# Order of weight chunks, refills, rows and scatters between attention and experts in an adaLN mixture-of-experts layer

## The chip, the cores and the metric

The kernel runs on one core of one Trainium2 chip. The metric is the time of the whole program on the device in microseconds (us). The core has five engines with instruction streams of their own: TensorE (PE: matmuls and transposes), VectorE (DVE), ScalarE (ACT), GpSimd (POOL, which here also issues the indirect DMAs) and SyncE (SP, which issues most of the plain DMAs). They wait for each other through semaphores. Each works its stream strictly in order, so a wait holds up all that stands behind it.

## The reference

```python
mod = (_silu(L0_c) @ L0_wmod).reshape(L0_c.shape[0], 6, 1, -1)
sa, ca, ga, sb, cb, gb = (mod[:, 0], mod[:, 1], mod[:, 2], mod[:, 3], mod[:, 4], mod[:, 5])
...
h = _layernorm(x, axis=-1) * (1 + ca) + sa
x = x + ga * _L0_attn_ref(h, ...)      # linear attention without softmax, group norm, projection
h = _layernorm(x, axis=-1) * (1 + cb) + sb
x = x + gb * _L0_ffn_ref(h, ...)
...
# _L0_ffn_ref: tokens choose two of 8 experts
logits = x @ gate_w.T
routing_weights, selected = phi_routing(logits)
wte = jnp.zeros((T, E), x.dtype).at[jnp.arange(T)[:, None], selected].add(routing_weights)
for e in range(E):
    h = jax.nn.silu(x @ w1[e].T) * (x @ w3[e].T)
    out = out + wte[:, e:e + 1] * (h @ w2[e].T)
```

There are 8 batches of 512 tokens, width 256, 8 experts, hidden width 1024, all in float32.

## The kernel before

**Attention part.** One step per batch. Each engine's `step(i, q)` works on several batches at once: the projections of batch i+1, the attention of batch i, second norm, gate logits and transposes of batch i-1, routing of batch i-2. The steps from 2 to 5 (B-3) run in a loop; the last ones (i = B-1, B and B+1, with B = 8) are written out, and they are the stretch of this text. `routed` on VectorE computes for each token its two slots (rows of the buffer `xg` in HBM, which has one region for each expert), and `scatter` on GpSimd issues 8 indirect DMAs per batch, each of 128 rows, into these slots. Batch B-2 takes its rows from the tile `h_mid`, batch B-1 from `kv`.

**Weights.** Products keep float32 precision by splitting each operand in a high and a low part. The weights of an expert come as 8 chunks of 128x768 (`load_chunk`, L314) in the tile `raw`; `high_weights` (L721, ScalarE) writes the high part to `whi` and `low_weights` (L1023, VectorE) the rest to `wlo`, in that order for each chunk. Only when VectorE is through with a chunk (semaphore `wp_l`) may the next expert's chunk be loaded into its place: `refill` on SyncE for expert 1, and on ScalarE for those after it. Expert 0's chunks are loaded near the kernel's start and prepared in the last steps of the attention part, in places written out by hand: `high_chunks` in ScalarE's `step`, `low_chunk(n)` in VectorE's `last_steps`. All chunk loads count on one semaphore `raw_ld`, and ScalarE waits for all 8 loads of an expert before it takes its first chunk.

**Experts.** For each expert, blocks of 512 rows (and tails of 128). SyncE loads a block's rows (`load_rows`, L386); TensorE's `turn(g)` (L595) transposes them; ScalarE and VectorE split them (`turned`, L797 and L1134). `up` (L611) makes the 8 slices f of the hidden layer, each 12 matmuls; ScalarE applies Silu (L828), VectorE multiplies (L1165), ScalarE and VectorE split the product (L807, L1154). There are two result buffers for the slices, so slice f needs VectorE's product of slice f-2. Then comes `turn(g + 1)`, the transposes of the *next* block, and then `down` (L623), 96 matmuls. VectorE's `gated` (L1182) multiplies the result by gates that GpSimd gathers (L1298 loads `meta`, L1305 gathers `gbr`), and GpSimd adds the rows to the output (L1318). For each expert `pad` (L323) writes a block of empty rows behind its last used slot.

**Who waits for what around the change.** The rows of block 0 need the scatters of the batches up to B-3 (the branch `short < 1`, taken here); the rows of all later blocks need every scatter. `turn(0)` needs for its second half also the base counts of the last `routed` (`rp_l`). The second norm of a batch on ScalarE (L707) needs GpSimd's `roots` (L1238, L1240, L1244), VectorE scales and shifts its result (L1040, L1045), TensorE transposes it (L579), ScalarE copies it (L785), TensorE makes the logits (L466), VectorE finds the two best and the mask, TensorE the ranks (L521), and VectorE's `routed` the slots. `keep_busy(n)` (L452) is n matmuls of 128x512 whose result nobody uses.

## Time and profile before

| | |
|---|---|
| time, median of 3 runs | 817.01 us (815.37 to 817.12) |
| the profiled execution, its time | 816.89 us |
| its span in the profile | 815.2 us |
| PE busy | 782.2 us (96%) |
| DVE busy | 456.6 us (56%) |
| ACT busy | 323.5 us (40%) |
| POOL busy | 310.8 us (38%) |
| instructions | 13340 |
| one DMA of rows, of a pad, of a weight chunk | 512, 532 and 384 KB |

The page's shares are a mean over two stages, the attention part up to some 205 us and the experts from 214 us on. An edit in the written-out steps between them can only be read in timelines of this stretch. In timelines, times count from the start of the span, a row joins equal instructions that follow each other, and the square brackets give how long the engine stood before the row and what ended that. In the chain of waits each piece is what the next one waited for. PEclk is TensorE's granted clock as a share of 2.4 GHz.

### The profile page before, as it was taken

The page shows a single profiled execution, that of the slowest core. Times are in us where ns is not written, and L with a number is a line of the kernel's source. Part 1 is how long each engine was busy: PE and PEld are TensorE (multiplying, and loading weights), DVE is VectorE, ACT ScalarE, POOL GpSimd, SP SyncE. Part 2 cuts the span into 40 slices and gives each one's busy share as a digit, 9 for nine tenths or more (in the row PEclk, how much of TensorE's full clock was granted, in tenths as well). Part 3 has the DMA queues.
Part 4 walks back from the last instruction along what each step waited for, and adds up shares of the span by engine and source line. Part 5 has one row for each costly group of instructions (what it writes and reads, how often), then busy time and mean ns, then how long its engine had stood idle before and what let it go on. Part 6 is the DMA issues. An engine that isn't in the chain of part 4 may idle for free.

```text
span 815.2 us, 13340 instructions
## 1 busy us (share of the span) xinstructions
PE 782.2 (96%) x4483; PEld 667.1 (82%) x4483; DVE 456.6 (56%) x1093; ACT 323.5 (40%) x529; POOL 310.8 (38%) x318
## 2 busy tenths in 40 slices
PE   5999999998889999999999999999999999999995
PEld 3778878877678889898988889898989889897985
DVE  4767889877764446535553743474365446434351
ACT  3454454533362344424442632353263334423240
POOL 2222566557744253243325043404325052243323
PEclk9999999998999999999999999999999999999998
DMA  9501322223867246153713443354237132232212
GB/s 362 192 20 46 101 99 99 99 99 126 267 157 187 51 72 180 35 107 74 193 35 72 129 109 74 73 162 99 48 80 203 37 50 45 36 60 54 48 33 24
DMA packets 44682, 82.25 MB, mean 101 GB/s; under 512 B 5778, under 2 KB 28634, under 8 KB 44354
## 3 DMA queue, kind: packets, MB, share of 16 engines
q0 software_dynamic: 16576, 26.30, 17.0%
q1 hardware_dynamic: 21124, 36.20, 13.6%
q10 hardware_dynamic: 6912, 18.88, 7.8%
q8 instruction: 37, 0.61, 0.3%
q14 instruction: 33, 0.27, 0.1%
HBM read 55.65 MB, written 26.10 MB: 100 GB/s over the span
## 4 chain that ended last, share of the span: by engine, by line
PE 80%; DVE 7%; POOL 4%; issue 4%; DMA 1%; ACT 1%; DVEq 0%; SPq 0%; ACTq 0%; POOLq 0%
PE ps L611 41%; PE ps L623 22%; PE ps L506 4%; POOL xg L1258 3%; PE ps L595 2%; PE ps L647 2%; PE ps L559 2%; PE ps L496 1%; DVE st L882 1%; PE ps L478 1%; PE ps L551 1%; DMA rows<-xg 1%; PE ps L466 1%; PE ps L662 1%; DVE X L1050 1%
## 5 line engine op out<-in xcount | busy, mean ns | idle before, releaser
L1318 POOL DMA_INDIRECT out<-ysb,rowid x67 | 106.9, 1596 | 312.7 <-DVE ysb L1182 276.1
L611 PE MATMUL ps<-xhi,whi 128*128 128x512 f32 x512 | 161.0, 395 | 0.9 <-DVE hf L1165 0.9
L611 PE MATMUL ps<-xlo,whi 128*128 128x512 f32 x512 | 160.9, 395 | 0.2 <-DVE xlo L1134 0.2
L611 PE MATMUL ps<-xhi,wlo 128*128 128x512 f32 x512 | 161.0, 395 | 0.0
L828 ACT ACTIVATE sg<-ps 128x512 f32<-128x512 f32 x128 | 76.6, 598 | 208.3 <-PE ps L611 208.3
L1165 DVE TENSOR_TENSOR hf<-ps,sg 128x512 f32<-128x512 f32 x128 | 88.5, 691 | 116.6 <-ACT sg L828 116.6
L623 PE MATMUL ps<-whi,hhi 128*128 128x256 f32 x512 | 144.7, 283 | 0.0
L623 PE MATMUL ps<-wlo,hhi 128*128 128x256 f32 x512 | 143.5, 280 | 0.0
L623 PE MATMUL ps<-whi,hlo 128*128 128x256 f32 x512 | 143.5, 280 | 0.0
L1154 DVE TENSOR_TENSOR hlo<-hf,hhi 128x512 fp32r<-128x512 f32 x128 | 88.6, 692 | 69.9 <-ACT hhi L807 69.9
L611 PEld LDWEIGHTS ps<-xlo,whi 128*128 128x128 f32 x512 | 96.0, 188 | 24.1 <-DVE xlo L1134 0.6
L611 PEld LDWEIGHTS ps<-xhi,wlo 128*128 128x128 f32 x512 | 96.1, 188 | 23.2
L611 PEld LDWEIGHTS ps<-xhi,whi 128*128 128x128 f32 x512 | 94.9, 188 | 23.9 <-DVE hf L1165 1.4
L807 ACT ACTIVATE hhi<-hf 128x512 fp32r<-128x512 f32 x128 | 81.0, 633 | 77.5 <-DVE hf L1165 76.7
L623 PEld LDWEIGHTS ps<-whi,hlo 128*128 128x128 f32 x512 | 96.5, 188 | 0.0
L623 PEld LDWEIGHTS ps<-whi,hhi 128*128 128x128 f32 x512 | 96.4, 188 | 0.0
L623 PEld LDWEIGHTS ps<-wlo,hhi 128*128 128x128 f32 x512 | 96.2, 188 | 0.0
L1305 POOL DMA_INDIRECT gbr<-gbscr,meta x67 | 70.8, 1057 | 37.3 <-issue 20.6
L1182 DVE SCALAR_TENSOR_TENSOR ysb<-ps,meta,gbr 128x256 f32<-128x256 f32 x67 | 31.5, 482 | 85.0 <-PE ps L623 77.9
L1258 POOL DMA_INDIRECT xg<-h,slot x48 | 48.6, 1013 | 40.6 <-DVE h L1016 27.0
L1023 DVE TENSOR_TENSOR wlo<-raw,whi 128x768 fp32r<-128x768 f32 x64 | 60.8, 954 | 4.0 <-ACT whi L721 3.0
L721 ACT ACTIVATE whi<-raw 128x768 fp32r<-128x768 f32 x64 | 52.3, 842 | 24.1 <-DVE wlo L1023 21.3
(183 smaller groups left out, 935.3 us busy)
## 6 DMA issues: line engine op xcount, KB each, us to landing
raw<-we ACTq DMA_DIRECT2D x48, 384.0 KB, 4.2
rows<-xg SPq DMA_DIRECT2D x20, 512.0 KB, 3.9
raw<-we SPq DMA_DIRECT2D x16, 384.0 KB, 5.6
xg<-padt SPq DMA_DIRECT2D x8, 532.0 KB, 7.5
out<-X SPq DMA_DIRECT2D x8, 512.0 KB
modb<-modscr SPq DMA_DIRECT2D x8, 384.0 KB, 4.1
X<-x SPq DMA_DIRECT2D x1, 2560.0 KB, 17.4
X<-x SPq DMA_DIRECT2D x3, 512.0 KB, 10.8
```

The source lines that it names most:

```text
L506: mm = pe.matmul(ps[(0, 1, 4, 5)[j]][:, :], h_[:, k, j * P:(j + 1) * P], w[:, k, D:3 * D], start=(n == 0 and k == 0), stop=(n == 2 and k = ...
L611: mm = pe.matmul(ps[f % 2 * 2 + n_][:, :], a[:, at:at + P], b_[:, k, :], start=(k == 0 and a is hi and b_ is xhi), stop=(k == KH - 1 and b ...
L623: mm = pe.matmul(ps[4 + t][:, 0:D], a[:, f, t * P:(t + 1) * P], b_[:, at:at + D], start=(f == 0 and a is hhi and b_ is hi), stop=(f == NF ...
L721: act.activation(whi[dst][:, bass.ds(chunk * WC, WC)], raw[:, bass.ds(chunk * WC, WC)], ACT.Copy)\
L807: act.activation(hhi[:, f, :], hf[:, f % 2, :], ACT.Copy).then_inc(hi_r, 1)
L828: act.activation(sg[:, f % 2, :], ps[f % 2 * 2][:, :], ACT.Silu).then_inc(sg_r, 1)
L1023: return dve.tensor_tensor(wlo[dst][:, bass.ds(chunk * WC, WC)], raw[:, bass.ds(chunk * WC, WC)], whi[dst][:, bass.ds(chunk * WC, WC)].bit ...
L1154: dve.tensor_tensor(hlo[:, f, :], hf[:, f % 2, :], hhi[:, f, :].bitcast(F32), ALU.subtract)\
L1165: dve.tensor_tensor(hf[:, f % 2, :], ps[f % 2 * 2 + 1][:, :], sg[:, f % 2, :], ALU.mult)\
L1258: pool.indirect_dma_start(xg, bass.IndirectOffsetOnAxis(ap=slots(b, q)[:, n:n + 1], axis=0), routed_rows(b, q)[:, n % NJ, :], None)\
L1305: pool.indirect_dma_start(gbr[:, t, :], None, gbscr, bass.IndirectOffsetOnAxis(ap=meta[:, t, E + 1:E + 2].bitcast(I32), axis=0))\
L1318: pool.indirect_dma_start(out, bass.IndirectOffsetOnAxis(ap=rowid[:, t:t + 1], axis=0), ysb[:, t, :], None, bounds_check=B * S - 1, oob_is ...
```

## The change

It does these things, all in the stretch between the two parts:

- Chunk loads count on two semaphores, one for chunks 0 to 3 and one for 4 to 7; ScalarE waits for each half before its first chunk.
- ScalarE: expert 0's chunks 1 to 7 are all made behind the second norm of batch B-2 (before: 1 and 2 there, 3 to 7 a step later).
- VectorE: chunks 0 to 3 before the shift of batch B-1, chunk 4 between mask and `routed` of batch B-1, chunks 5 to 7 behind the table (before: 0; 1; 2 to 4; 5; then 6 and 7).
- TensorE: filler matmuls 12, 22, 3, 6, 3, 8 (before 12, 18, 0, 10, 4, 10 and 2 more behind the last ranks); expert 0's up matmuls wait chunk by chunk for `wp_l`.
- SyncE: refills 0 to 3 ahead of the first rows, the fifth behind them, the last three behind the pad of expert 0 (before: 2, 4, 2); for expert 0 the rows of block 1 go before the pad of expert 1.
- GpSimd: the first of batch B-3's 8 scatters is issued before the last `roots`.

```diff
-        raw_ld = sem("raw_ld")
+        raw_ld = [sem(f"raw_ld{n}") for n in range(2)]
...
-                          we[bass.ds(e, 1), :, n * WC:(n + 1) * WC].rearrange("o p n -> (o p) n")).then_inc(raw_ld, 16)
+                          we[bass.ds(e, 1), :, n * WC:(n + 1) * WC].rearrange("o p n -> (o p) n")).then_inc(raw_ld[n // NCHH], 16)
...
-            refill(0, 2)
+            refill(0, 4)
...
-            refill(2, NCH - 2)
+            refill(4, 5)
...
-            refill(NCH - 2, NCH)
+            refill(5, NCH)
...
-                if more:
-                    pad(sp, e + 1)
                 full = again + 1
-                with sp.If(again > 0):
-                    with sp.Fori(1, full) as k:
-                        load_rows(e * CAP + k * BLK, g0 + k)
+                if e:
+                    pad(sp, e + 1) if more else None
+                    with sp.If(again > 0):
+                        with sp.Fori(1, full) as k:
+                            load_rows(e * CAP + k * BLK, g0 + k)
+                else:
+                    with sp.If(again > 0):
+                        load_rows(BLK, 1)
+                    pad(sp, 1)
+                    with sp.If(again > 1):
+                        with sp.Fori(2, full) as k:
+                            load_rows(k * BLK, k)
...
                 if not cur and not prv and old:
-                    keep_busy(10)
+                    keep_busy(8)
                     ranks()
-                    keep_busy(2)
...
                 if cur and not nxt:
-                    keep_busy(18)
+                    keep_busy(22)
                 if prv and not cur:
-                    keep_busy(10)
+                    keep_busy(6)
...
+                if cur and not nxt:
+                    keep_busy(3)
                 if prv and not cur:
-                    keep_busy(4)
+                    keep_busy(3)
                     ranks()
...
+            def chunk_of(at):
+
+                return (at + P - 1) // WC
...
-                hold(pe, wp_l, (e + 1) * NCH if e else UPC)
+                if e:
+                    hold(pe, wp_l, (e + 1) * NCH)
...
                     for f in range(NF):
+                        if first and not e:
+                            pe.wait_ge(wp_l, chunk_of(2 * KH * F - F + f * P) + 1)
                         up(g, f)
...
-                act.wait_ge(raw_ld, 16 * NCH)
                 for n in chunks:
+                    if n % NCHH == 0:
+                        act.wait_ge(raw_ld[n // NCHH], 16 * NCHH)
                     high_weights(0, n)
...
-                    high_chunks((1, 2))
+                    high_chunks(range(1, NCH))
...
-                    high_chunks((3, 4, 5, 6, 7))
...
-                    if n == 0:
-                        hold(act, raw_ld, (e + 2) * (16 * NCH))
+                    if n % NCHH == 0:
+                        hold(act, raw_ld[n // NCHH], (e + 2) * (16 * NCHH))
...
-                low_chunk(0)
+                for n in range(4):
+                    low_chunk(n)
                 shift_rows(B - 1, 0, scale_rows(B - 1, 0))
                 keep_logits(B - 2)
                 two_best(B - 2)
                 routing(B - 2)
-                low_chunk(1)
                 routed(B - 2, 0)
-                for n in range(2, 5):
-                    low_chunk(n)
                 keep_logits(B - 1)
                 two_best(B - 1)
                 routing(B - 1)
-                low_chunk(5)
+                low_chunk(4)
                 routed(B - 1, 1)
...
-            for n in range(6, NCH):
+            for n in range(5, NCH):
                 low_chunk(n)
...
                     scatter(i - 3, 1 - q, SPLIT)
+                    scatter(i - 2, q, 0, 1)
                     roots(i, None, i + 4)
-                    scatter(i - 2, q)
+                    scatter(i - 2, q, 1)
```

## Rows read from the trace of the kernel before

**Rows 1.** Waits of TensorE from 214 us on: us in total, times, longest us

```profile
PE ps L595 <- DMA rows<-xg: 1.6, 1, 1.6
```

**Rows 2.** The chain that ended last, in order of time: start us, us, what

```profile
205.83 1.75 POOL xg L1258
...
227.44 4.25 DMA xg<-kv,slot_last
233.77 6.71 DMA rows<-xg
240.61 1.07 PE ps L595 x8
...
253.08 22.54 PE ps L611 x96
```

**Rows 3.** Timeline of TensorE: start us, us, engine, line, operation, tiles, count, [idle before]

```profile
191.40 1.09 PE L579 MATMUL ps<-C,h_mid 128*128 128x128 f32 x8 [1.98 <-DVE h_mid L1045]
...
196.12 4.61 PE L452 MATMUL ps<-hTh,wqh 128*128 128x512 f32 x10
200.53 1.19 PE L579 MATMUL ps<-C,kv 128*128 128x128 f32 x8
...
202.49 0.51 PE L521 MATMUL ps<-mk,trib 128*128 128x8 bf16 x14
...
211.60 1.91 PE L595 MATMUL ps<-C,rows 128*128 128x128 f32 x8
...
214.69 0.74 PE L611 MATMUL ps<-xhi,whi 128*128 128x512 f32 x2
...
227.56 0.73 PE L611 MATMUL ps<-xhi,whi 128*128 128x512 f32 x2 [0.95 <-DVE hf L1165]
```

**Rows 4.** The timeline of ScalarE, same columns

```profile
192.10 1.08 ACT L785 ACTIVATE hT<-ps 128x512 f32<-128x512 f32 x2 [6.43 <-PE ps L579]
...
202.43 3.78 ACT L721 ACTIVATE whi<-raw 128x768 fp32r<-128x768 f32 x5
...
224.46 0.85 ACT L721 ACTIVATE whi<-raw 128x768 fp32r<-128x768 f32 x1 [2.81 <-DMA raw<-we]
```

**Rows 5.** The timeline of VectorE, same columns

```profile
195.17 1.23 DVE L1040 TENSOR_TENSOR kv<-kv,modb 128x1024 f32<-128x1024 f32 x1 [2.95 <-ACT kv L707]
...
200.26 0.19 DVE L993 TENSOR_TENSOR mk<-oh 128x32 bf16<-128x32 f32 x1
...
203.13 0.22 DVE L1001 TENSOR_TENSOR eu<-ex,un 128x64 f32<-128x64 f32 x1 [1.82 <-PE ps L521]
...
204.93 2.69 DVE L1023 TENSOR_TENSOR wlo<-raw,whi 128x768 fp32r<-128x768 f32 x3
...
219.39 0.68 DVE L1165 TENSOR_TENSOR hf<-ps,sg 128x512 f32<-128x512 f32 x1
```

**Rows 6.** The timeline of GpSimd, same columns

```profile
189.26 0.92 POOL L1238 TENSOR_SCALAR ve<-mv 128x4 f32<-128x4 f32 x1 [1.76 <-DVE nm L890]
...
192.43 0.20 POOL L1244 TENSOR_TENSOR nm<-nm,rs 128x4 f32<-128x4 f32 x1 [0.18 <-POOL rs L1240]
...
202.60 0.96 POOL L1258 DMA_INDIRECT xg<-h,slot  x1 [0.31 <-issue]
```

**Rows 7.** Stretches: start:end, length, busy us of each engine, PEclk, DMA share, GB/s

```profile
196.00:201.00 5.00, 5.00 (x15) 3.93 (x15) 4.79 (x28) 0.00 (x0) 4.08 (x4) 0.52 0.32 111
...
211.00:215.00 4.00, 4.00 (x14) 2.98 (x14) 2.47 (x16) 1.49 (x4) 3.09 (x4) 0.57 1.02 402
```

**Rows 8.** The timeline of SyncE's DMA issues, same columns

```profile
206.06 0.38 SPq L386 DMA_DIRECT2D rows<-xg  x1
...
232.50 0.59 SPq L323 DMA_DIRECT2D xg<-padt  x1
```

**Rows 9.** The load of the first rows (issued at 206.06), stretch 205 to 209

```profile
DMA to landing us min/median/max: 3.9/3.9/3.9
```

**Rows 10.** The timeline of VectorE at the end of block 0 of expert 0

```profile
250.75 0.48 DVE L1182 SCALAR_TENSOR_TENSOR ysb<-ps,meta,gbr 128x256 f32<-128x256 f32 x1 [5.76 <-DMA gbr<-gbscr,meta]
```

More of the change, by code:

```diff
@@ L36 @@
 WC = 3 * KH * F // NCH
-UPC = -(-2 * KH * F // WC)
+NCHH = NCH // 2
 EPS = 1e-5
```

## The prediction

> **What bounds the kernel.** I read three views in this order. The waits of TensorE from 214 us on come first: behind the attention part TensorE waits for hardly anything, and its longest wait is one of 1.6 us for a DMA [rows 1]. So the experts' stretch is TensorE's own work, and only what comes before its second block of rows can be shortened. The chain that ended last then shows how it enters this stretch: from 205 to 228 us it is no compute engine but GpSimd's scatters, then their landing, the rows of the second block (issued 233.77, landed 240.48), and TensorE from 240.61 on [rows 2]; from there it is TensorE to the end. Third come the timelines of the engines between 184 and 257 us, to see which of two paths into that point at 240.61 is later:
> - path U, TensorE's: the first block's rows, its transposes at 211.60, the up matmuls of eight slices f from 214.69 [rows 3]. The next block's 96 up matmuls took 22.54 us, 2.8 a slice [rows 2]. Here they took until 238.8: 24.1, that is 22.5, plus 1.1 in front of slice 4 (which starts at 227.56 after TensorE had stood 0.95 for a product of VectorE) [rows 3], plus 0.5 of starting gaps in slice 0.
> - path R, the rows': routing of batch B-2, 16 scatters, landing, rows.
> R ends 1.7 us behind U. A change must shorten both.
>
> **Part 1, ScalarE's chunks 1 to 7 right behind the second norm of B-2.** The five copies that ran in 3.78 us from 202.43 move behind two others into the 6.43 us in which ScalarE stood idle before it copied h2T at 192.10 [rows 4]; 2.6 us of cover stay: cost nothing. At their old place they hid behind VectorE, so this alone gives nothing, but it lets VectorE's halves of the chunks go early. The two halves of the load signal change nothing here: the loads are from the kernel's start.
>
> **Part 2, VectorE's chunks 0 to 3 before the shift of B-1.** A train of three took 2.69 us, one 0.95, a pitch of 0.87 [rows 5], so four take 3.56. At this place VectorE had one chunk (0.95) and then waited 2.95 until 195.17 for ScalarE's norm [rows 5]: 3.9 us. Cover that stays: 0.35 us. But GpSimd's last root step (192.43, two operands in SBUF) [rows 6], on which this norm waits, now meets such a chunk. What the rows show: the scatter that started at 205.83, inside the train from 204.93, took 1.75 us, the undisturbed one at 202.60 took 0.96 [rows 2, 5, 6]; 0.79 more, about until the train's third chunk started. So GpSimd waits up to one pitch, and gets in between two chunks. The root step would be free at 193.0 and done at 193.2, the norm 0.3 us late: cost 0.3 (bounds 0, and 2.1, the rest of the train, if GpSimd gets in only behind the whole train).
> A rule of the Trainium skill (SBUF — State Buffer, Who interferes with whom) says that a VectorE instruction with two SBUF inputs holds up a GpSimd instruction that reads SBUF, which fits the root step. It also infers that such a tensor_tensor doesn't hold up the making of descriptors; the 1.75 us of the scatter speak against that. By the page no scatter would be stretched and path R would be 2.5 us shorter; by the row it is not. The forecast needs neither, since U is later than R in both.
>
> **Part 3, TensorE's fillers: 10 fewer around B-2 and B-1.** The ten filler matmuls at 196.12 ran at 1.2 GHz (4.61 us; the granted clock over 196 to 201 was 0.52) [rows 3, 7], after an idle time of 1.98 us before 191.40 [rows 3]. They delayed the transposes of B-1 to 200.53, although VectorE had the rows ready by 197.66 (two steps of 1.23 from 195.17) [rows 3, 5]. Now 22 fill up the idle time before 191.40, 3 follow, and 6 stand before the transposes, which start at 197.95. The ranks of B-2 then wait for VectorE's mask (200.45, now 200.75) [rows 5] and no longer for PE, which came to them at 202.49 [rows 3]: 1.7 us earlier. Should the clock fall all the same, six fillers take 2.8 us (6 by 0.46) from 196.1 and the ranks come at 201.4: 0.6 of the 1.7 is lost.
>
> **Part 4, VectorE: chunks 1 to 5 no longer between the routing steps.** The step that waits for the ranks starts at 203.13-1.7 = 201.4, and the first scatter 2.70 us behind it, at 204.1 instead of 205.83 [rows 2, 5]. For batch B-1, VectorE finishes B-2 1.9 us later (203.3), needs 2.8 for its mask as for B-2's (197.66 to 200.45), one chunk of 0.87, and 0.9 to the base counts that the transposes wait for: 207.8, which is before the rows of part 5, so no bound. What is late next is the first rows (part 5). Three chunks instead of two stand before VectorE's first product: 0.87 more against a slack of 0.7 (product done 219.39+0.68 = 220.1, slice 2 due at 214.69+0.5+5.6 = 220.8) [rows 3, 5]; cost 0.1.
>
> **Part 5, GpSimd: one scatter of B-3 before the last roots.** It goes in front of the root step of 189.26, where GpSimd had been idle for 1.76 us, and a scatter with its gap takes 1.27; the root step (0.92 us for four elements a partition) stood behind VectorE's two-operand instruction in any case: cost 0 (bound 0.3) [rows 6]. Seven are left; the last starts a pitch of 1.27 earlier, less the 0.3 of part 2 and 0.3 for a chunk it meets: 201.9 instead of 202.60 [rows 6]. SyncE issued the first rows 3.46 us later [rows 6, 8], so now at 205.4; they land 3.9 us later [rows 9], at 209.3, and the up matmuls start 3.09 us after the transposes (211.60 to 214.69) [rows 3], at 212.4. TensorE is idle for some 3 us before, since the ranks of B-1 now end at 206.5; the clock was 0.57 over 211 to 215 in a like place [rows 7]. Now the slow time can reach into the up matmuls: 0 to 1.1 us, I take 0.5.
> The four refills move from 206 to 192; they land before 202. The fifth waits for chunk 4 (206.9), and behind it on SyncE stands only the pad of expert 0: nobody waits for that before 229.
>
> **Part 6, the second half of the load signal.** ScalarE waited 2.81 us for all eight refills, of which the last two go out only behind VectorE's last chunks, before expert 1's first chunk at 224.46 [rows 4]; VectorE's product and so slice 4 stood behind it: 1.1 us [rows 3]. With a signal for chunks 0 to 3, long there, this is gone. Late next would be the wait before chunk 4, which comes after the up matmuls.
>
> **Part 7, TensorE's waits by slice, SyncE's rows before the pad.** Slices 0 to 5 need five chunks and 6, 7 six; they are there by 216: cost 0. The rows of block 1 were issued 1.3 us behind the pad [rows 2, 8] and took 6.71 us against 3.9 for the first rows [rows 2, 9]. Now they go first.
>
> **The sum.** U: 212.4 + 0.5 (clock) + 22.5 + 0.5 + 0.1 = 236.0. R: the 16 scatters and the last one's landing took 25.9 us, from 205.83 to 227.44+4.25 = 231.7 [rows 2]; from 204.1 they are landed at 230.0, rows issued 0.7 later (before, 0.8 to the pad and 1.3 from there to the rows, 0.6 of it the pad's own) [rows 2, 8], landed 3.9 to 6.7 after that: 234.6 to 237.4, I take 4.5 and get 235.2. So U is the later one: transposes at 236.1 instead of 240.61, 4.5 us gained (1.8 start, 1.0 stall, 1.7 rows). Behind it only TensorE's work follows, and the profiled execution (816.9 us, span 815.2; within 0.02% of the median 817.01) becomes **812.4 us**.
>
> **Rivals.**
> A: GpSimd waits for whole trains of chunks (the 2.1 of part 2, again 2 in the train of three at 215). First rows and routing 2 us later, R at 238.6: gain 2, 814.9. For it: 1.75 us could be read so; against it: the scatter ended while the last chunk of the train was running. 0.13.
> B: the rows of block 1 are slow without the pad too, since GpSimd's meta load, expert 1's refills and the pad right behind share the engines. 6.7 us and 0.3 of a later start: 237.7, gain 3: 813.9. 0.13.
> C: what is gained is given back one block later, and the time stays within 0.2%. VectorE stood for 5.76 us for the gathered gates until 250.75 [rows 10], and its product for block 1 can only be done 5.0 us after that (four such steps, three chunks, the product). TensorE now wants this product at 236.1+12.5 (240.61 to 253.08, [rows 2]) +5.6 = 254.2, so the gates must be there by 249.2. The gates' chain (meta load, four gathers) starts with the scatters' landing, 1.7 earlier, and I take 0.5 more off since the pad no longer goes ahead of the meta load: 248.5. Slack 0.7. If the gates come 1.4 to 4.4 us later than they did (252.1 to 255.1), the time is 815.3 to 818.3.
> D, slower: the same place, with the pad of expert 1 now behind the rows of block 1 and the rows of expert 1 waiting for it, so that both fall on the gathers. From gates at 253.7 on, more is lost than gained; with a wait twice as long as the 5.76, so at 256.5, the stall is 7.3 and the time 819.7. Against it: rows and a pad of over 500 KB each went beside these gathers before, too. 0.04.
> That the change doesn't do what it says is unlikely, since each wait that goes is in the trace.
>
> **How the numbers follow.** The forecast has 0.62, its own range 811.2 (no clock loss, rows at 234.6) to 813.4. A 0.13, B 0.13, C 0.08, D 0.04. The range 811.0 to 815.4 takes in A and B and leaves out C, D and a little on each side. 0.2% is 1.6 us, what a measurement of this kernel can tell from no change. Faster 0.88, same 0.08, slower 0.04.
>
> **What would show it.** After: transposes of B-1 near 198; first scatter of B-2 near 204; first up matmul near 212.4; no stall at slice 4; ScalarE's first refill copy without a DMA wait; rows of block 1 issued before the pad and landed by 236; TensorE's transposes of block 1 near 236 without a DMA wait; VectorE's gate wait ending by 249. Wrong if the norm of B-1 starts at 195 (A), if TensorE waits for rows (B) or stands at slice 2 of block 1 (C, D).

## The result and the profile after

| | before | after |
|---|---|---|
| time, median of 6 runs | 816.24 us (814.66 to 817.58) | 812.00 us (811.47 to 812.45) |
| profiled execution: its time, its span | 816.89, 815.2 us | 811.64, 809.9 us |
| busy PE, DVE, ACT, POOL | 782.2, 456.6, 323.5, 310.8 us | 777.5, 456.5, 323.3, 309.1 us |

The ratio of the times is 0.9935 (95% interval 0.9917 to 0.9952): the change saves 0.65%, where 0.55% was forecast (4.5 of 816.9 us). The two profiled spans differ by 5.3 us. TensorE reaches the transposes of block 1 6.4 us earlier, and behind them it needs 1.1 us more. Both numbers are read in the rows below. (Lines of the kernel after stand up to 15 lines lower; L607 is now `turn`, L624 `up`, L636 `down`, L1271 `scatter`.)

The timeline of TensorE after, beside [rows 3]:

```profile
191.43 1.10 PE L585 MATMUL ps<-C,h_mid 128*128 128x128 f32 x8 [1.05 <-DVE h_mid L1060]
...
197.85 1.09 PE L585 MATMUL ps<-C,kv 128*128 128x128 f32 x8 [1.08 <-DVE kv L1060]
...
200.75 0.51 PE L528 MATMUL ps<-mk,trib 128*128 128x8 bf16 x14 [1.10 <-DVE mk L1008]
...
208.17 1.78 PE L607 MATMUL ps<-C,rows 128*128 128x128 f32 x8 [1.54 <-DMA rows<-xg]
...
211.13 1.04 PE L624 MATMUL ps<-xhi,whi 128*128 128x512 f32 x2
...
234.23 1.03 PE L607 MATMUL ps<-C,rows 128*128 128x128 f32 x8
...
252.92 0.73 PE L624 MATMUL ps<-xhi,whi 128*128 128x512 f32 x2 [0.61 <-DVE hf L1178]
```

The transposes of B-1 start at 197.85 (before 200.53), the ranks of B-2 at 200.75 (202.49), the transposes of block 0 at 208.17 (211.60), its up matmuls at 211.13 (214.69), the transposes of block 1 at 234.23 (240.61), and no bracket stands there: the wait for the rows and the one in front of slice 4 are gone. A new wait stands at 252.92, slice 2 of block 1, for VectorE's product.

The chain that ended last, beside [rows 2]. It no longer goes through the rows of block 1 but through the meta load and the gathers of the gates:

```profile
204.09 0.96 POOL xg L1271
...
224.36 3.46 DMA xg<-kv,slot_last
...
228.53 4.89 DMA meta<-xg
...
234.26 1.00 POOL gbr L1319
...
238.49 6.95 DMA gbr<-gbscr,meta
...
252.17 0.70 DVE hf L1178
...
252.92 7.27 PE ps L624 x30
```

ScalarE, VectorE, GpSimd and SyncE after, beside [rows 4], [rows 5], [rows 6] and [rows 8]:

```profile
184.14 5.24 ACT L736 ACTIVATE whi<-raw 128x768 fp32r<-128x768 f32 x7
192.13 1.09 ACT L801 ACTIVATE hT<-ps 128x512 f32<-128x512 f32 x2 [2.75 <-PE ps L585]
193.20 2.08 ACT L722 ACTIVATE kv<-X,nm,rs 128x256 f32<-128x256 f32 x4
...
218.26 0.84 ACT L736 ACTIVATE whi<-raw 128x768 fp32r<-128x768 f32 x1
...
251.54 0.60 ACT L843 ACTIVATE sg<-ps 128x512 f32<-128x512 f32 x1 [3.39 <-issue]
```

```profile
191.29 3.56 DVE L1038 TENSOR_TENSOR wlo<-raw,whi 128x768 fp32r<-128x768 f32 x4
195.31 1.23 DVE L1055 TENSOR_TENSOR kv<-kv,modb 128x1024 f32<-128x1024 f32 x1 [0.47 <-ACT kv L722]
...
216.53 0.68 DVE L1178 TENSOR_TENSOR hf<-ps,sg 128x512 f32<-128x512 f32 x1
...
245.47 0.48 DVE L1195 SCALAR_TENSOR_TENSOR ysb<-ps,meta,gbr 128x256 f32<-128x256 f32 x1 [5.89 <-DMA gbr<-gbscr,meta]
```

```profile
192.45 0.71 POOL L1257 TENSOR_TENSOR nm<-nm,rs 128x4 f32<-128x4 f32 x1 [0.18 <-POOL rs L1253]
...
201.59 0.96 POOL L1271 DMA_INDIRECT xg<-h,slot  x1 [0.30 <-issue]
204.09 0.96 POOL L1271 DMA_INDIRECT xg<-h_mid,slot_last  x1 [1.55 <-DVE h_mid L1031]
...
214.40 1.31 POOL L1271 DMA_INDIRECT xg<-kv,slot_last  x1 [0.30 <-issue]
```

```profile
192.27 2.94 SPq L314 DMA_DIRECT2D raw<-we  x4
204.20 0.38 SPq L386 DMA_DIRECT2D rows<-xg  x1
...
228.23 0.39 SPq L386 DMA_DIRECT2D rows<-xg  x1
229.41 0.59 SPq L323 DMA_DIRECT2D xg<-padt  x1
```

ScalarE makes seven chunks in 5.24 us and still stands idle for 2.75 (6.43 before); its first chunk for expert 1 at 218.26 waits for no DMA (2.81 before). VectorE's train of four ends 0.47 us before the shift can start. GpSimd's root step at 192.45, 0.20 long before, takes 0.71.

TensorE's granted clock over three stretches after, beside [rows 7] (the clock is the third number from the right):

```profile
206.00:208.00 2.00, 0.51 (x14) 0.41 (x14) 1.93 (x12) 1.07 (x2) 1.46 (x2) 1.00 0.91 323
208.00:212.00 4.00, 3.83 (x13) 2.99 (x14) 1.75 (x9) 1.08 (x2) 3.01 (x4) 0.57 0.87 279
212.00:214.00 2.00, 2.00 (x9) 1.43 (x8) 1.76 (x10) 0.00 (x0) 1.70 (x2) 1.00 0.84 285
```

In this execution it no longer falls between 194 and 202 (before, 0.50 over 194 to 198), but it is at 0.57 on the mean of 208 to 212, after TensorE had stood 1.54 us before 208.17. Another execution of the same kernel ("after again" below) had it at 0.77 over 202 to 206 and at 0.50 over 206 to 208, so already before that wait.

The fillers don't hold the clock every time. Nine of the profiles in this text are of kernels with the new fillers around batches B-2 and B-1. In six of them the clock stood at 1.00 until 202; in three (e5, e7, e10) it fell between 194 and 198 and stayed at 0.50 until past 206. In all five profiles with the old fillers it was at 0.50 to 0.60 over 194 to 198. The stretch in e7, columns as in [rows 7]:

```profile
198.00:206.00 8.00, 8.00 (x45) 7.09 (x44) 7.52 (x41) 5.00 (x8) 5.01 (x5) 0.50 0.40 118
```

### The profile page after: what moved, and what is told of

Read it like the earlier page. It is cut to its first block, busy times and chain, and to the rows that moved or that the text cites. A ratio compares the mean times of both kernels' runs of the same rounds, so it can differ in the third digit from the quotient of the medians.

```text
span 809.9 us, 13345 instructions
## 1 busy us (share of the span) xinstructions
PE 777.5 (96%) x4481; PEld 663.7 (82%) x4481; DVE 456.5 (56%) x1093; ACT 323.3 (40%) x529; POOL 309.1 (38%) x318
## 4 chain that ended last, share of the span: by engine, by line
PE 78%; DVE 8%; issue 4%; POOL 4%; DMA 2%; ACT 1%; DVEq 0%; ACTq 0%; POOLq 0%
PE ps L624 41%; PE ps L636 20%; PE ps L513 4%; POOL xg L1271 2%; PE ps L660 2%; PE ps L607 2%; PE ps L565 2%; PE ps L503 1%; DVE st L897 1%; PE ps L485 1%; DMA gbr<-gbscr,meta 1%; PE ps L557 1%; PE ps L675 1%; DVE X L1065 1%; PE ps L492 1%
## 5 line engine op out<-in xcount | busy, mean ns | idle before, releaser
L624 PE MATMUL ps<-xhi,whi 128*128 128x512 f32 x512 | 161.5, 396 | 0.6 <-DVE hf L1178 0.6
L624 PE MATMUL ps<-xhi,wlo 128*128 128x512 f32 x512 | 161.2, 396 | 0.0
L624 PE MATMUL ps<-xlo,whi 128*128 128x512 f32 x512 | 161.1, 395 | 0.0
L636 PE MATMUL ps<-whi,hhi 128*128 128x256 f32 x512 | 144.9, 283 | 0.0
L636 PE MATMUL ps<-whi,hlo 128*128 128x256 f32 x512 | 143.7, 281 | 0.0
L636 PE MATMUL ps<-wlo,hhi 128*128 128x256 f32 x512 | 143.7, 281 | 0.0
L624 PEld LDWEIGHTS ps<-xlo,whi 128*128 128x128 f32 x512 | 96.1, 188 | 23.7 <-DVE xlo L1147 0.3
L624 PEld LDWEIGHTS ps<-xhi,wlo 128*128 128x128 f32 x512 | 96.2, 188 | 23.2
L624 PEld LDWEIGHTS ps<-xhi,whi 128*128 128x128 f32 x512 | 95.1, 188 | 23.7 <-DVE hf L1178 1.1
L636 PEld LDWEIGHTS ps<-whi,hlo 128*128 128x128 f32 x512 | 96.5, 189 | 0.0
L636 PEld LDWEIGHTS ps<-whi,hhi 128*128 128x128 f32 x512 | 96.5, 188 | 0.0
L636 PEld LDWEIGHTS ps<-wlo,hhi 128*128 128x128 f32 x512 | 96.3, 188 | 0.0
L1271 POOL DMA_INDIRECT xg<-h,slot x48 | 48.7, 1014 | 40.2 <-DVE h L1031 27.0
```

What stands on the lines that cost most here:

```text
L624: mm = pe.matmul(ps[f % 2 * 2 + n_][:, :], a[:, at:at + P], b_[:, k, :], start=(k == 0 and a is hi and b_ is xhi), stop=(k == KH - 1 and b ...
L636: mm = pe.matmul(ps[4 + t][:, 0:D], a[:, f, t * P:(t + 1) * P], b_[:, at:at + D], start=(f == 0 and a is hhi and b_ is hi), stop=(f == NF ...
L1271: pool.indirect_dma_start(xg, bass.IndirectOffsetOnAxis(ap=slots(b, q)[:, n:n + 1], axis=0), routed_rows(b, q)[:, n % NJ, :], None)\
```

## The experiments

My theory was that TensorE enters the transposes of block 1 with the later of two paths, its own (U) and that of the rows (R), and that from then on nothing else binds. After the result a second part was added to it: a third path, from the gathered gates to VectorE's first product of block 1, is the new limit. The rivals: each stall that is removed is saved by itself; or the whole gain comes from one part. Kernels were made from both sides, the kernel before with single edits and the changed kernel with single parts undone. One part was not undone alone: TensorE's waits for `wp_l` chunk by chunk. With the one wait for six chunks of before, the up matmuls could only start when the sixth was done, near 214.9 (the first of VectorE's train of three from 213.92), and not at 211.13; so the late chunks 5 to 7 need this edit. That is an estimate from the rows, not a run.

This table has what the rows of all profiles show, in us: start of the transposes of block 0, of its up matmuls, of the transposes of block 1; gates there; VectorE's product done; and the span behind the start of the transposes of block 1 ("rest"). "Ratio" is that of the time to the kernel before on the same occasion; its 95% interval reaches some 0.0015 to 0.0026 to either side, 1.2 to 2.1 us.

| kernel | median | ratio | span | block 0 | up | block 1 | gates | product | rest |
|---|---|---|---|---|---|---|---|---|---|
| before | 816.24 | 1 | 815.2 | 211.60 | 214.69 | 240.61 | 250.75 | 258.15 | 574.6 |
| after | 812.00 | 0.9935 | 809.9 | 208.17 | 211.13 | 234.23 | 245.47 | 252.86 | 575.7 |
| after again | 811.57 | 0.9935 | 809.6 | 208.14 | 211.28 | 234.34 | 245.19 | 252.64 | 575.3 |
| e1 | 817.18 | 0.9987 | 815.5 | 213.13 | 216.22 | 240.68 | 249.60 | 257.45 | 574.8 |
| e2 | 815.29 | 0.9982 | 813.4 | 211.51 | 214.59 | 238.76 | 247.93 | 255.52 | 574.6 |
| e3 | 814.42 | 0.9962 | 812.8 | 211.81 | 214.89 | 237.86 | 247.94 | 255.35 | 574.9 |
| e4 | 813.56 | 0.9951 | 811.8 | 210.15 | 212.77 | 235.88 | 247.33 | 254.75 | 575.9 |
| e5 | 813.72 | 0.9959 | 813.2 | 208.51 | 211.62 | 236.94 | 246.01 | 255.19 | 576.3 |
| e6 | 812.69 | 0.9948 | 810.9 | 208.43 | 211.57 | 236.15 | 245.76 | 253.18 | 574.7 |
| e7 | 813.22 | 0.9953 | 811.1 | 209.57 | 212.72 | 235.68 | 246.69 | 254.09 | 575.4 |
| e8 | 811.69 | 0.9941 | 809.1 | 208.17 | 211.31 | 234.37 | 244.78 | 251.03 | 574.7 |
| e9 | 813.00 | 0.9949 | 812.1 | 210.48 | 213.63 | 237.34 | 244.22 | 253.97 | 574.8 |
| e10 | 812.40 | 0.9939 | 811.2 | 210.84 | 213.05 | 236.18 | 246.83 | 254.25 | 575.0 |
| e11 | 810.39 | 0.9922 | 809.9 | 209.08 | 212.16 | 235.35 | 246.36 | 252.09 | 574.5 |

The medians were taken on different occasions; the kernel before had 816.24 with "after", 817.58 with e1 to e4, 817.07 with e5, e7, e8 and e11, and 817.02 with "after again", e6, e9 and e10. So ratios compare better than medians, except within one occasion; a difference under 1 us is not worth reading in either. Starts in the trace are sharper, but each is of one execution, and whole profiles are shifted by up to 1 us already at 190.

### The kernel before with single edits

**e1, the load signal in two halves alone.**

```diff
-        raw_ld = sem("raw_ld")
+        raw_ld = [sem(f"raw_ld{n}") for n in range(2)]
...
+                    if n % NCHH == 0:
+                        hold(act, raw_ld[n // NCHH], (e + 2) * (16 * NCHH))
```

> The kernel before, with the load signal in two halves alone. Theory (TensorE enters the transposes of block 1 with the later of two paths: its own up matmuls, U, and the rows of block 1, R; here R is later by 1.7 us): U gets 1.1 us shorter, TensorE's wait for the rows grows from 1.6 to about 2.7 us, the transposes of block 1 stay at 240.6 and the time stays within 0.3 us of the kernel before. Rival (each stall that is removed is saved): the time falls by 1.1 us.

```profile
240.68 1.07 PE L596 MATMUL ps<-C,rows 128*128 128x128 f32 x8 [1.34 <-DMA rows<-xg]
```

Ratio to the kernel before 0.9987 (0.9970 to 1.0003). In this execution the first up matmul was 1.5 us late (216.22), yet the transposes of block 1 came at 240.68 with a wait of 1.34 for the rows. The stall in front of slice 4 is gone, and TensorE still stands there for the rows, so this point was not moved by it: the theory of two paths holds in the trace, "each stall is saved" doesn't. The times don't tell the two apart: no gain would be 1, the 1.1 us of the rival 0.9987, and the interval holds both.

**e2, rows of block 1 ahead of the pad alone.**

```diff
-                if more:
-                    pad(sp, e + 1)
...
+                else:
+                    with sp.If(again > 0):
+                        load_rows(BLK, 1)
+                    pad(sp, 1)
...
```

> The kernel before, with the rows of block 1 ahead of the pad of expert 1 alone. Theory: the rows are issued 1.4 us earlier and land in 3.8 to 4.5 instead of 6.7 us, at about 237; U (238.9) is now the later path, and the transposes of block 1 come at 238.9, 1.7 us earlier. The chain from the gates to VectorE's first product of block 1 (gates at 250.4, product 7.4 us later at 257.8) is then due at 257.0 and gives back about 0.8: the time falls by 0.9. Rival (the rows take 6.7 us because of the other transfers, not the pad): rows at 239.1, time down by at most 1.4 at the transposes. Second rival (the gates have the slack that I gave them): the time falls by the whole 1.7.

The transposes of block 1, then GpSimd's meta load and first gather, then VectorE's first gated step:

```profile
238.76 1.03 PE L602 MATMUL ps<-C,rows 128*128 128x128 f32 x8
```

```profile
232.34 0.84 POOL L1305 DMA_DIRECT2D meta<-xg  x1 [4.04 <-DMA xg<-kv,slot_last]
236.81 1.00 POOL L1312 DMA_INDIRECT gbr<-gbscr,meta  x1 [3.64 <-DMA meta<-xg]
```

```profile
247.93 0.48 DVE L1189 SCALAR_TENSOR_TENSOR ysb<-ps,meta,gbr 128x256 f32<-128x256 f32 x1 [3.82 <-DMA gbr<-gbscr,meta]
```

Ratio 0.9982 (0.9966 to 0.9997). The transposes come at 238.76 without a wait, as expected (238.9). But nothing is given back (rest 574.6): the gates came at 247.9 and not at 250.4. In the kernel before GpSimd had stood 6.09 us for the small meta load, here it stands 3.64. Whether the order of pad and rows does that is not shown. Over all profiles this wait is 4.9, 5.1 and 6.1 us with the pad ahead (e5, e1, before) and 3.6 to 5.7 in the eleven with the rows ahead (4.89 in the changed kernel); from the issue of the meta load to the gates it takes 16.9, 16.2 and 18.3 us against 15.6 to 17.1. So the late gates of the kernel before, 18.3, are the odd ones, and I had compared with them. The ratio, 1.5 us give or take 1.3, doesn't tell the 0.9 of the theory from the 1.7 of the second rival; the rows speak for the rival.

**e3, both.**

> The kernel before with both edits. Theory of two paths: the transposes of block 1 come at 237.7, 2.8 to 2.9 us earlier, more than the sum of the two single gains. Theory of the gates (they are tied to the scatters' end, which neither edit moves): the product is done at 257.8 where TensorE wants it at 255.8, so TensorE stands there for about 2 us and the time falls by only 0.9, as with the rows alone. Rival (gates have slack): it falls by 2.8.

```profile
237.86 1.04 PE L603 MATMUL ps<-C,rows 128*128 128x128 f32 x8
```

Ratio 0.9962 (0.9945 to 0.9979). At the transposes of block 1, the parts of 1.1 and 1.7 us were seen as 0 and 1.85 alone and as 2.75 together: the signal is worth 0.9 as soon as the rows are out of its way. The ratios alone (1.1, 1.5 and 3.1 us, each give or take 1.3 or more) couldn't show this. The expectation that the gates would take back 2 us was wrong: they came at 247.94, as in e2, and the product at 255.35 was early enough.

### The changed kernel with single parts undone

**e4, the filler matmuls of before.**

```diff
-                    keep_busy(8)
+                    keep_busy(10)
                     ranks()
+                    keep_busy(2)
...
-                    keep_busy(22)
+                    keep_busy(18)
...
-                    keep_busy(6)
+                    keep_busy(10)
...
-                if cur and not nxt:
-                    keep_busy(3)
                 if prv and not cur:
-                    keep_busy(3)
+                    keep_busy(4)
                     ranks()
```

> The changed kernel with the filler matmuls of before (12, 18, 0, 10, 4, 10 and 2). Theory: the clock falls again or ten fillers stand before the transposes of B-1; the ranks of B-2 and its scatters come 0.5 to 1.7 us later. U doesn't hang on that (first rows wait for batch B-3): transposes of block 1 still near 234.2, since the rows of block 1 land before (232 + 1.7). But the gates come later by as much, and TensorE's stall at slice 2 of block 1 grows from 0.6 to between 1.1 and 2.3: the time rises by 0.5 to 1.7 us against the changed kernel, all of it in that stall. Rival (fillers don't matter now): no difference.

```profile
210.94 0.66 PE L606 MATMUL ps<-C,rows 128*128 128x128 f32 x4 [0.19 <-DVE base L1022]
...
235.88 1.04 PE L606 MATMUL ps<-C,rows 128*128 128x128 f32 x8
...
254.80 0.73 PE L623 MATMUL ps<-xhi,whi 128*128 128x512 f32 x2 [0.82 <-DVE hf L1177]
```

The time is 1.3 us above the changed kernel by the ratios (1.6 to 2.0 by the medians), as expected. But the first half of the expectation was wrong: the transposes of block 1 came at 235.88 and not at 234.2. A late B-2 makes VectorE late for B-1 too. In TensorE's stream the ranks of B-1 stand ahead of the transposes of block 0; they ran at 209.24 (206.13 in the changed kernel), and so the transposes started at 210.15 instead of 208.17, the second half waiting 0.19 for the base counts besides (the bracket at 210.94). So U does hang on the fillers, through B-1, and nearly all of the loss is there: the wait for the gates' chain, 0.82, is only 0.2 longer than the 0.61 of the changed kernel.

**e5, the pad again ahead of the rows of block 1.**

> The changed kernel with the pad of expert 1 again ahead of the rows of block 1. Theory: the rows land at 235.5 to 236.5 instead of 232.1, so TensorE waits for them and its transposes of block 1 come 1.4 to 2.3 us later than 234.2; the gates come 2.5 us later too (the meta load and gathers have the pad ahead of them again), so VectorE's first product of block 1 is done near 255.5 instead of 252.9 and sets the time: 2.6 us above the changed kernel. Rival (gates don't matter): 1.4 to 2.3 above it.

```profile
236.94 1.75 PE L600 MATMUL ps<-C,rows 128*128 128x128 f32 x8 [2.11 <-DMA rows<-xg]
```

```profile
234.83 1.00 POOL L1312 DMA_INDIRECT gbr<-gbscr,meta  x1 [4.85 <-DMA meta<-xg]
```

The wait for the rows is back, with 2.11 us. The time rose by 1.7 to 2.2 (813.72), which fits 1.4 to 2.3 from the rows better than the 2.6 by the gates; these came only 0.5 later than in the changed kernel, and GpSimd's wait for the meta load was as long as there (4.85 against 4.89), although the pad went ahead. In this execution TensorE's clock was at 0.57 over 237 to 241, behind that wait, and transposes and down matmuls took 13.9 instead of 12.2 us; its own time (814.88) was the highest of its nine runs.

**e6, one load signal.**

> The changed kernel with one load signal again. Theory: ScalarE's first chunk for expert 1 waits for the refills issued last (near 217), until 221.5; its Silu of slice 2 and VectorE's product come late, and slice 4 of block 0 starts 1.2 to 1.6 us late. The transposes of block 1 come 1.2 to 1.6 us later, but the wait of 0.6 us for the gates' chain in block 1 disappears, since that chain doesn't hang on it: 0.6 to 1.0 us above the changed kernel. Rival (costs simply add up): 1.2 to 1.6 above it.

```profile
221.69 0.85 ACT L736 ACTIVATE whi<-raw 128x768 fp32r<-128x768 f32 x1 [2.92 <-DMA raw<-we]
```

```profile
224.87 0.70 PE L624 MATMUL ps<-xhi,whi 128*128 128x512 f32 x2 [1.27 <-DVE hf L1177]
...
236.15 1.04 PE L607 MATMUL ps<-C,rows 128*128 128x128 f32 x8
```

ScalarE's wait for the last refill (2.92 us) and TensorE's in front of slice 4 (1.27) are back, the wait in slice 2 of block 1 is gone (rest 574.7), and the median is 1.1 above "after again". That is the expected pattern; the size is between the two theories' ranges, so only the rows decide. All four runs (812.64 to 813.23) lie above the four of "after again" (811.23 to 812.45), on the same occasion.

**e7, the chunk order of before** on ScalarE and VectorE, with SyncE's refills 2, 4, 2.

```diff
-            refill(0, 4)
+            refill(0, 2)
...
-            refill(4, 5)
+            refill(2, NCH - 2)
...
-                    high_chunks(range(1, NCH))
+                    high_chunks((1, 2))
...
+                    high_chunks((3, 4, 5, 6, 7))
...
-                for n in range(4):
-                    low_chunk(n)
+                low_chunk(0)
...
+                low_chunk(1)
                 routed(B - 2, 0)
+                for n in range(2, 5):
+                    low_chunk(n)
...
-                low_chunk(4)
+                low_chunk(5)
...
```

> The changed kernel with the chunk order of before on ScalarE and VectorE, and SyncE's refills 2, 4, 2 to match. Theory: B-2's scatters start as early as now (204.1), but chunks 1 to 4 stand before B-1's mask again: base counts at about 210.5, transposes of block 0 end 1.5 us later, up matmuls start at 212.8 instead of 211.1; transposes of block 1 near 235.8. VectorE's trains of chunks stretch more scatters (1 to 1.3 us in sum), the gates come as much later and the product is done near 254.0: the time 1 to 1.7 us above the changed kernel. Rival (the chunk order only matters through the scatters' start): no difference.

```profile
201.21 0.96 POOL L1274 DMA_INDIRECT xg<-h,slot  x1 [0.30 <-issue]
204.06 1.75 POOL L1274 DMA_INDIRECT xg<-h_mid,slot_last  x1 [1.89 <-DVE h_mid L1032]
```

```profile
201.22 0.33 SPq L314 DMA_DIRECT2D raw<-we  x1
205.41 0.38 SPq L386 DMA_DIRECT2D rows<-xg  x1
```

The time is 1.2 to 1.6 us above the changed kernel, the product was done at 254.09, and the scatters of B-2 and B-1 were stretched by 2.7 us in all against 1.3 in the changed kernel, as expected. The up matmuls came at 212.72, also as expected, but not for the expected reason: the base counts were there by 210.34, in time for the second half of the transposes. These had started 1.4 late, at 209.57, and waited for the rows (0.34), so that number was met by luck. The cause stands in SyncE's rows, and I had not expected it: the last scatter of B-3 was issued at 201.21, as early as in the changed kernel, but the first rows went out 4.2 us later, at 205.41. In the changed kernel that took 2.6 (201.59 to 204.20), in the kernel before 3.46. The kernel before has the same refill in its own trace too (334 ns to issue, at 201.3):

```profile
L314 SPq DMA_DIRECT2D raw<-we x1: 334/334/334, 201.3 to 201.3; - x1
```

In both slow cases a refill of 384 KB was issued at 201.2 to 201.3, in the middle of these scatters; in the changed kernel all four early refills go out by 195. The other profiles agree. In all five with a refill there (before, e1, e2, e3, e7) SyncE issued the rows 3.4 to 4.2 us after the last scatter started, in all nine without it 2.6 to 2.8.

**e9, all scatters of B-3 behind the last roots.**

> The changed kernel with all eight scatters of B-3 behind the last roots. Theory: the first rows are issued 1.27 us later (a scatter with its gap), the transposes of block 0 come at 209.4 instead of 208.2, the transposes of block 1 1.0 to 1.3 us later; B-2's scatters start at 204.1 as now, so the gates stay, and the wait of 0.6 in block 1 is eaten up: 0.4 to 0.7 us above the changed kernel. Rival (the early scatter delays the roots, so taking it away gains 0.1 to 0.3 at the norm of B-1): the norm starts earlier than 193.2 and the time falls.

```profile
206.28 0.38 SPq L386 DMA_DIRECT2D rows<-xg  x1
```

The time is 1.4 us above "after again" (1.1 by the ratios), against 0.4 to 0.7 expected; all four runs lie above its four. This execution was 0.7 us late already at GpSimd's roots; with that off, the first rows are issued 1.4 us and the transposes of block 1 2.3 us later, and the wait in block 1 is gone (rest 574.8). Some 0.6 of the 2.3 are TensorE's clock, which stood at 0.50 over 206 to 214: the up matmuls of block 0 took 23.7 us instead of 23.1. The norm did not come earlier, so the early scatter costs nothing at the roots.

### The gates' path, and the clock

**e8, VectorE's chunks 4 to 7 of expert 1 before its wait for the gates** (block 0 of expert 0 only).

```diff
+                    if first and more and not e:
+                        for t in range(NT):
+                            prepare(NF // 2 + t)
                     for t in range(NT):
-                        if first and more:
+                        if first and more and e:
                             prepare(NF // 2 + t)
                         gated(g, t, t0 + t, NT)
```

> The changed kernel, and in block 0 of expert 0 VectorE makes expert 1's chunks 4 to 7 before it waits for the gates, not between the four gated steps. Theory (the chain gates, VectorE's chunks 5 to 7, ScalarE's refills, its Silu, VectorE's product sets the start of slice 2 of block 1): ScalarE is through with its refills before 243, its Silu runs when TensorE has slice 0, and the product is bound by the gates only through four gated steps (245.5 + 1.7 + 0.7 = 247.9), long before it is due at 252.3. TensorE's wait of 0.6 us in slice 2 goes: 0.6 to 0.7 us less than the changed kernel. Rival (that wait hangs on the gates' landing itself): no difference.

```profile
244.78 1.27 DVE L1198 SCALAR_TENSOR_TENSOR ysb<-ps,meta,gbr 128x256 f32<-128x256 f32 x3 [1.86 <-DMA gbr<-gbscr,meta]
246.71 0.48 DVE L1198 SCALAR_TENSOR_TENSOR ysb<-ps,meta,gbr 128x256 f32<-128x256 f32 x1 [0.67 <-PE ps L636]
250.34 0.69 DVE L1178 TENSOR_TENSOR hf<-ps,sg 128x512 f32<-128x512 f32 x1 [3.14 <-ACT sg L843]
```

In the changed kernel, 7.4 us lie between the gates and the end of the product (245.47 to 252.86), and the chain shows of what they consist: gated steps and chunks until 249.3, then ScalarE's last refill (issued at 249.44) and 1.8 us in which its sequencer works on registers and branches until the Silu at 251.54. Here the chunks run before the gates, the Silu waits for TensorE alone, and TensorE's wait in slice 2 is gone (rest 574.7 against 575.3 and 575.7). So the path is shown. (The gates came 0.7 earlier in this execution, but they don't bind here in any case: the last gated step started 3.6 us before the product, and between the two VectorE stood 3.14 for the Silu.) In the time nothing is seen (811.69 against 812.00 and 811.57; ratio to the kernel before 0.9941, 0.9921 to 0.9961): 0.6 us is less than these runs can tell.

**e10, six more fillers between the last ranks and the transposes of block 0**, and **e11, e8 and e10 together.**

```diff
                     keep_busy(8)
                     ranks()
+                    keep_busy(6)
```

> The changed kernel with the six fillers between the last ranks and the transposes of block 0, chunks 5 to 7 still between the gated steps. Theory of the gates' chain: what the fillers gain or lose before the transposes of block 1 (up to 0.6 gained at 2.4 GHz, up to 1 lost where they run at 1.2 GHz) is met by the chain's 252.9, so the time stays within 0.3 us of the changed kernel. Rival (the 1.6 us between the changed kernel and the one with both edits came from the fillers): 0.6 us or more below the changed kernel.

> As the one before, and six filler matmuls between the last ranks and the transposes of block 0, where TensorE stood idle from 206.5 to 208.2 and the clock then fell to 0.5 until 212.1. Theory: they fit before the rows land at 208.1 (six take 1.3 us) and keep the clock at 1.00, so transposes, fillers and the first up matmuls run at 2.4 GHz: the first slice is done 0.5 to 1 us earlier, and now nothing behind gives it back: 1.1 to 1.6 us below the changed kernel. Rival (the clock falls all the same, since TensorE was idle around 200 and 205 too): as the one before, or up to 0.3 above it where fillers run at half rate into the transposes.

The clock in e11's profile:

```profile
206.00:208.00 2.00, 2.00 (x18) 1.71 (x19) 1.93 (x11) 0.94 (x2) 1.39 (x3) 0.50 1.00 352
208.00:212.00 4.00, 3.72 (x15) 2.83 (x13) 0.80 (x5) 0.97 (x2) 3.09 (x4) 0.64 0.84 278
```

e10 was measured at 812.40, 0.8 above "after again" by the medians and 0.3 by the ratios, where at most 0.3 was expected; the runs of the two overlap, so the expectation is neither met nor missed. It is above and not below, which speaks, weakly, against the rival. e11 was at 810.39, ratio to the kernel before 0.9922 (0.9896 to 0.9948), the lowest of all. Three of its four runs were at 810.0 to 810.6, but the profiled one is the other, 811.67: there the six fillers ran at 1.2 GHz (2.91 us) and held the transposes back until 209.08. e10's profile can't be read for the added fillers alone: its clock had fallen by 198, before they come, so TensorE reached the ranks of B-1 2.2 us late, at 208.33, and the six fillers took another 2.23. So both traces show fillers that cost; that others save where the clock stands high is likely from the three fast runs, but no trace of it was caught. e11's interval overlaps that of the changed kernel (0.9919 to 0.9952 in "after again"); that it is the better kernel is likely, not shown.

> The changed kernel unchanged, as the mark for the three beside it on the same chip. Expected 812.0 us, 0.65% below the kernel before.

Ratio 0.9935 (0.9919 to 0.9952), the same as before.

## Where the prediction held, and the steps that failed

The sign was right, and the time (812.0 against 812.4) lay within the range of 811.0 to 815.4. But it was met partly by luck, since two wrong steps oppose each other:

- **The start of block 0 (part 5) was mis-sized.** It was put down as 1.8 us gained and gained 3.56, so TensorE reached the transposes of block 1 6.4 us earlier and not 4.5.
- **"Behind it only TensorE's work follows" (the sum) was wrong.** The path from the gates to VectorE's product of block 1 was priced at 5.0 us, with a slack of 0.7. It took 7.4, TensorE stood 0.61 us for it, and in all 1.1 us were lost where the sum had nothing.

In order of the parts:

- **Part 1** right: cover left 2.75 us (2.6 forecast).
- **Part 2** right in kind: the root step waited for part of a chunk, 0.51 us, and the norm came 0.13 late (193.20 against 193.07; 0.3 forecast). Rival A is out: GpSimd gets in between two chunks. The Trainium skill (SBUF — State Buffer, Who interferes with whom) says that a VectorE instruction with two SBUF inputs holds up a GpSimd instruction that reads SBUF, and the root step agrees (0.71 us for 0.20). It infers besides that a tensor_tensor leaves descriptor making alone, but the indirect DMAs were stretched: the one at 214.40, issued into VectorE's train of three, took 1.31 us against 0.96, and the old order of chunks (e7) brought 1.75 back. Whether it is their descriptor making or their reading of the slots that waits, no trace here tells.
- **Part 3** right in the profiled execution: transposes of B-1 at 197.85 (197.95), ranks at 200.75 (200.75), clock at 1.00. In three of nine profiles with these fillers the clock fell all the same. And I had not seen that the fillers act on B-1 too, and through its ranks on block 0 (e4).
- **Part 4** right: first scatter at 204.09 (204.1). The product of slice 0, done at 217.2, made slice 2 wait for under 0.1 us.
- **Part 5, mis-sized.** The first rows were issued at 204.20, not 205.4. The last scatter was there 0.3 earlier than I had it, and SyncE issued the rows 2.6 us after its start, where I had carried over 3.46 from the kernel before. I wrote that the four refills move from 206 to 192. In fact the first was at 192 already and the second at 201.3, in the middle of the scatters. I priced only where the refills go (they land before 202, hence cost nothing) and put their old place at nothing; it had cost 0.8 us, and e7 brings the loss back. The 0.5 us for the clock was the other half. It did fall (0.57), but mostly on the transposes and fillers, and the up matmuls took 23.1 us, the sum of their terms without a loss for the clock.
- **Part 6** right: 1.1 us in front of slice 4, gone; e1, e3 and e6 show it to be worth nothing or 0.9 to 1.3, by which path is late.
- **Part 7 and R** right in order, wrong in size: R was at 232.0 (228.23 + 3.8), below U at 234.2; forecast 235.2 and 236.1. The rows were issued 2.5 us earlier than I had it. I had kept the 25.9 us of the 16 scatters and the last one's landing, but they took 23.7, since VectorE's chunks now stretch the scatters by 1.3 us instead of 2.6 and the last one landed in 3.46 instead of 4.25. The rows then took 3.8 and not 4.5. e1 to e3 show the later of two paths in TensorE's brackets: with e1 the wait for the rows stays, with e2 and e3 it is gone.
- **Rival C, the second failed step,** was the right place with a wrong price. I took 5.0 us from gates to product, the sum of VectorE's own steps. It is 7.4 in every profile where the gates bind this product, since ScalarE's Silu stands behind its last refill, which waits for VectorE's last chunk. The kernel before has it too: gates at 250.75, product done at 258.15. I had read the 2.45 us before that product as a wait for TensorE; it was this, since ScalarE's last refill was issued at 254.7 and its Silu came 2.1 us later, as in the changed kernel. The gates came 3 us earlier than I had them (245.5 for 248.5), with R, and that hid most of the error. TensorE stood 0.61 us there. Of the other 0.5 us of the 1.1, 0.1 is in the rest of block 1, none in the blocks between, and 0.3 behind the start of the last block's transposes (22.3 against 22.0 us). Other profiles of the changed family have 22.0 to 22.3 too (e11 22.0, e8 22.2, e5 22.3), so this part is scatter between executions.
- **Rivals B and D** didn't occur: without the pad ahead the rows took 3.7 to 3.9 us in nine of eleven profiles, 5.0 in e4 and 5.8 in e9, and 5.8 to 6.7 with it ahead (before, e1, e5).

## What to carry to other kernels

Where an engine enters a stretch with the later of several paths, write each down with its time, and price an edit by the maximum; an edit that moved nothing in the trace alone (e1) was worth 0.9 us there beside another. Follow a path through every engine that stands in order on it, its DMA issues and waits too: the sum of one engine's steps was short by 2.4 us of 7.4. Before a difference between two single profiles is put down to an edit, look at the same interval in all the others: the 2.5 us that e2 seemed to take from the meta load is within what it varies by. And a transfer that is moved also frees its old place: look at what was landing there.

## What the hardware showed that I had not expected

- 512 KB of rows issued behind a pad of 532 KB took 5.8 to 6.7 us to land in three profiles, and 3.7 to 3.9 in nine of the eleven with the rows ahead. The wait for a 20 KB load near the same pad varies too much to tell: 4.9 to 6.1 us with the pad ahead, 3.6 to 5.7 without.
- The last of a row of scatters was seen by SyncE 2.6 to 2.8 us after its start in nine profiles with no 384 KB refill issued beside the last ones, and after 3.4 to 4.2 in the five with one in their midst.
- Between ScalarE's last refill and its first instruction of the next block lie 1.8 us of register and branch work in its sequencer (249.78 to 251.54 in the changed kernel; the same in "after again").
- Six fillers took 2.91 us where the clock was at 0.50 (e11), and the transposes that they should speed up started at 209.08 instead of 208.17. The same fillers around B-2 and B-1 held the clock at 1.00 until 202 in six profiles and not in three.
